# Kernel-feature attention: scores of two heads from the two halves of the partitions, and another hand-over in front of the stage

### Which function is being tuned?

```python
def _softmax_features(x, proj, is_query):
    d = x.shape[-1]
    xn = x * d ** (-0.25)
    u = jnp.einsum('bhnd,md->bhnm', xn, proj)
    diag = 0.5 * jnp.sum(jnp.square(xn), axis=-1, keepdims=True)
    if is_query:
        stab = jnp.max(u, axis=-1, keepdims=True)
    else:
        stab = jnp.max(u, axis=(-2, -1), keepdims=True)
    ratio = proj.shape[0] ** (-0.5)
    return ratio * (jnp.exp(u - diag - stab) + EPS)
...
h = _layernorm(x, ln1_g, ln1_b)
qkv = h.reshape(B, N, H, Dh).transpose(0, 2, 1, 3)
q_p = _softmax_features(qkv, proj, is_query=True)
k_p = _softmax_features(qkv, proj, is_query=False)
k_sum = jnp.sum(k_p, axis=-2)
d_inv = 1.0 / jnp.einsum('bhnm,bhm->bhn', q_p, k_sum)
ctx = jnp.einsum('bhnm,bhnd->bhmd', k_p, qkv)
attn = jnp.einsum('bhnm,bhmd,bhn->bhnd', q_p, ctx, d_inv)
```

### What does the change do?

Two heads of a chunk are scored in one step, each from its own 64 partitions of `FT` and of the projection, and into its own bank. Pair p + 1 is scored at steps 0, 2, 4, 6 and 7 of the ten steps of pair p, always into the first two banks; the first pair, which runs ahead of the others, alternates between four. Maxima, peaks and shifts go by pairs, the exponentials have room for four heads. The copies to `htp` and to `VF` are gone. The opening block no longer waits for its feature stores to land: ScalarE waits for them before the first exponential, and the block after the attention before it reads them. GpSimd places 34 columns of edges in the opening block instead of 40, and the `recycle` between the two blocks is left out.

```diff
-SCATTERED = (40, EC)
+SCATTERED = (34, EC)
...
                 sp.wait_ge(rested, NT)
+                sp.wait_ge(k.features_kept[0], BOTH * 3)
+                sp.wait_ge(k.features_kept[1], BOTH * 2)
                 send(sp, k.XN, rows_of(k.features), k.features_back)
...
-    kept = [k.sem(f"features_kept{i}") for i in range(2)]
+    kept = k.features_kept = [k.lasting_sem(f"features_kept{i}") for i in range(2)]
...
                     send(sp, rows_of(k.features)[:, 2 * i:2 * i + 2, :], HS[:, 2 * (i % 2):2 * (i % 2) + 2, :], kept[i % 2])
-                sp.wait_ge(kept[0], BOTH * 3)
-                sp.wait_ge(kept[1], BOTH * 2)
...
+    SC, G5, PAIRS = SC0, NT // 2, HEADS0 // 2
+    AHEAD = ((0, 0), (0, 2), (0, 4), (1, 1), (1, 2))
...
+        QE, KP, QT = sb("fav_QE", [PT, 4, NT, M0]), sb("fav_KP", [PT, NT, M0]), sb("fav_QT", [128, 2, 2, N])
+        CT1, OT, CX, eps = sb("fav_CT", [DH0 + 1, M0]), sb("fav_OT", [DH0 + 1, N]), sb("fav_CX", [128, 2, DH0 + 1]), sb("fav_eps", [128, 1])
...
+        place = lambda h: h % 4
+        score_bank = lambda p, g, i: (2 * (g % 2) if p == 0 else 0) + i
...
+                def score(p, g):
+
+                    if p > 0:
+                        pe.wait_ge(s["q"], 2 * G5 * p + 2 * g)
+                    elif g >= 2:
+                        pe.wait_ge(s["q"], 2 * (g - 1))
+                    for t in (2 * g, 2 * g + 1):
+                        for i in range(2):
+                            half = slice(DH0 * i, DH0 * (i + 1))
+                            mm = pe.matmul(U(score_bank(p, g, i))[:, t % 2, :], k.FT[half, p, t * PT:(t + 1) * PT],
+                                           k.proj[half, i, :], start=True, stop=True)
+                    mm.then_inc(s["u"], 1)
+
+                def turn_peaks(p):
+                    pe.wait_ge(s["peak"], 2 * p + 2)
+                    for i in range(2):
+                        mm = pe.transpose(PEAKS[:, i, :], pk[:, i:i + 1], k.ident[0:PT, 0:PT])
+                    mm.then_inc(s["peakT"], 1)
+
+                def spread_tops(p):
+                    pe.wait_ge(s["top"], p + 1)
+                    pe.matmul(TOP, k.ones[0:1, 0:PT], g1[:], start=True, stop=True).then_inc(s["spread"], 1)
...
+                for g in range(G5):
+                    score(0, g)
+                turn_peaks(0)
+                for p in range(PAIRS):
+                    more = p < PAIRS - 1
+                    pe.wait_ge(s["q"], 2 * G5 * (p + 1))
+                    for i in range(2):
+                        h = 2 * p + i
                         for g in range(G5):
-                            if not (last and j == 3):
-                                score(h + 1, (j + 1) % 4, g) if j < 3 else score_next(h + 1, g)
-                            turn_q(h, j, g)
-                            if g == 0:
-
-                                pe.wait_ge(s["top"], h + 1)
-                                pe.matmul(k.PS[0:PT, 7, 128:129], k.ones[0:1, 0:PT], g1[:], start=True, stop=True)\
-                                    .then_inc(s["spread"], 1)
-                            if before and g == 0:
+                            if more and (i, g) in AHEAD:
+                                score(p + 1, AHEAD.index((i, g)))
+                            if i == 0 and g == 0:
+                                spread_tops(p)
+                            turn_q(h, g)
+                            if h >= 1 and g == 0:
                                 turn_context(h - 1)
-                            if before and g == 1:
-                                pe.wait_ge(s["shift"], h + 1)
-                                attend(h - 1, j + 1)
-                            if before and g == 2:
+                            if h >= 1 and g == 1:
+                                pe.wait_ge(s["shift"], p + 1)
+                                attend(h - 1)
+                            if h >= 1 and g == 3:
                                 turn_output(h - 1)
-                        pe.wait_ge(s["vf"], h + 1)
-                        for t in range(NT):
-                            if t in (0, 4, 7):
-                                pe.wait_ge(s["kp"], G5 * h + {0: 3, 4: 4, 7: 5}[t])
-                            mm = pe.matmul(CTX, VF[:, t, :], KP[:, t, :], start=(t == 0), stop=(t == NT - 1))
-                        mm.then_inc(s["ctx"], 1)
-
-                def score_next(h, g):
-
-                    pe.wait_ge(s["q"], G5 * h + (g + 1))
-                    if g == 0:
-                        pe.wait_ge(s["copied"], next_pair[0])
-                    for i in range(2):
-                        t = 2 * g + i
-                        mm = pe.matmul(U[:, g % 2, i, :], htp[:, 0, t * PT:(t + 1) * PT], proj[:, 0, :],
-                                       start=True, stop=True)
-                    mm.then_inc(s["u"], 1)
-
-                next_pair = [None]
-
-                def score(h, j, g):
-
-                    pe.wait_ge(s["q"], G5 * h + (g + 1))
-                    if g == 0:
-                        pe.wait_ge(s["copied"], this_pair[0] + (j // 2 + 1))
-                    for i in range(2):
-                        t = 2 * g + i
-                        mm = pe.matmul(U[:, (5 * j + g) % 2, i, :], htp[:, j // 2, t * PT:(t + 1) * PT],
-                                       proj[:, j % 2, :], start=True, stop=True)
-                    mm.then_inc(s["u"], 1)
-
-                this_pair = [0]
-                for g in range(G5):
-                    score(0, 0, g)
-                next_pair[0] = 3
-                quad(0, True, False)
-                with pe.Fori(1, QUADS - 1) as q:
-                    this_pair[0], next_pair[0] = 2 * q, 2 * q + 3
-                    quad(4 * q, False, False)
-                this_pair[0] = 2 * (QUADS - 1)
-                quad(4 * (QUADS - 1), False, True)
+                        if more and i == 1:
+                            turn_peaks(p + 1)
+                        context(h)
...
+                def exps(p, g):
                     for i in range(2):
-                        t = 2 * g + i
-                        ins = act.activation(QE[:, j % 2, t, :], U[:, (5 * j + g) % 2, i, :], ACT.Exp, scale=SC,
-                                             bias=NB[:, j % 2, t:t + 1])
-                    ins.then_inc(s["q"], 1)
-
-                def keep_context(p):
-                    act.wait_ge(s["ctT"], p + 1)
+                        act.wait_ge(s["bias"], 2 * G5 * p + 2 * g + i + 1)
+                        h = 2 * p + i
+                        for t in (2 * g, 2 * g + 1):
+                            ins = act.activation(QE[:, place(h), t, :], U(score_bank(p, g, i))[:, t % 2, :], ACT.Exp, scale=SC,
+                                                 bias=NB[:, place(h), t:t + 1])
+                        ins.then_inc(s["q"], 1)
+
+                def keep_turned(h, g):
+                    n = G5 * h + g
+                    act.wait_ge(s["turned"], n + 1)
+                    act.activation(QT[:, h % 2, :, 2 * g * PT:(2 * g + 2) * PT],
+                                   k.PS[:, 2 + n % 2, 0:4 * PT].rearrange("p (m n) -> p m n", m=2),
+                                   ACT.Identity, bias=eps[:]).then_inc(s["qt"], 1)
+
+                def decay(h):
+                    act.wait_ge(s["shift"], h // 2 + 1)
+                    if h >= 1:
+                        act.wait_ge(s["kp"], G5 * h)
+                    act.activation(SK[:], RM[:, place(h), :], ACT.Exp, scale=SC, bias=NK[:, h % 2:h % 2 + 1])\
+                        .then_inc(s["decay"], 1)
+
+                def store_context(h):
+                    act.wait_ge(s["ctx"], h + 1)
+                    act.activation(CT1[:], CTX, ACT.Copy).then_inc(s["ct"], 1)
+
...
+                act.wait_ge(k.features_kept[0], BOTH * 3)
+                act.wait_ge(k.features_kept[1], BOTH * 2)
+                act.wait_ge(s["eps"], 1)
+                for g in range(G5):
+                    exps(0, g)
+                for p in range(PAIRS):
+                    for i in range(2):
+                        h = 2 * p + i
                         for g in range(G5):
-                            if not (last and j == 3):
-                                exps(h + 1, (j + 1) % 4, g)
-                            act.wait_ge(s["turned"], G5 * h + (g + 1))
-                            act.activation(QT[:, j % 2, :, 2 * g * PT:(2 * g + 2) * PT],
-                                           k.PS[:, 2 + (5 * j + g) % 2, 0:4 * PT].rearrange("p (m n) -> p m n", m=2),
-                                           ACT.Identity, bias=eps[:]).then_inc(s["qt"], 1)
+                            keep_turned(h, g)
+                            if h >= 1 and g == 0:
+                                keep_context(h - 1)
+                            if p < PAIRS - 1 and (i, g) in AHEAD:
+                                exps(p + 1, AHEAD.index((i, g)))
                             if g == 1:
```

(210 more changed lines are left out.)

28 lines of the change are left out of this document (1 added, 27 removed).

### What does the profiler show before the change?

The page is one execution under the profiler, slowest core; times in us unless marked ns, Lnnn a source line. Parts: engine busy times, 40 slices in busy tenths (PEclk is TensorE's granted clock), DMA queues, the critical chain, the costliest instruction groups (busy, mean ns, idle before and its releaser), DMA issues. The chain is left out here.

```text
span 1932.3 us, 19217 instructions
## 1 busy us (share of the span) xinstructions
PE 1668.4 (86%) x6394; PEld 1011.1 (52%) x6395; DVE 971.6 (50%) x1934; ACT 671.2 (35%) x1255; POOL 364.5 (19%) x310
## 2 busy tenths in 40 slices
PE   3969999699899996799994599997989799968698
PEld 2646666366565553466662366653433255735364
DVE  6635555799983224021111576646765544546222
ACT  2445555564332110111111234316765642322111
POOL 0577774000000000344431000000000000000354
PEclk9989999899999997899997799998988898979799
DMA  6210001200303333644436311010000100044654
GB/s 153 49 33 2 2 2 4 66 1 1 80 1 105 106 111 110 198 122 130 121 116 204 80 32 48 1 52 0 1 1 1 49 1 0 1 147 143 186 172 128
DMA packets 89438, 133.44 MB, mean 69 GB/s; under 512 B 49116, under 2 KB 61392, under 8 KB 89108
## 3 DMA queue, kind: packets, MB, share of 16 engines
q1 hardware_dynamic: 54446, 84.74, 15.0%
q0 software_dynamic: 34912, 47.66, 9.5%
HBM read 101.82 MB, written 34.03 MB: 70 GB/s over the span
## 5 line engine op out<-in xcount | busy, mean ns | idle before, releaser
L1572 POOL DMA_INDIRECT moe_ring<-normal_rows,LT x40 | 48.5, 1213 | 985.9 <-DVE LT L1515 938.4
L272 POOL DMA_INDIRECT edge_list<-KEY,EPOS x160 | 196.8, 1230 | 115.9 <-issue 56.8
L1634 PE MATMUL PS<-moe_W,moe_ring 128*125 x480 | 166.6, 498 | 3.0 <-ACT moe_ring L1696 3.0
L1656 PE MATMUL PS<-moe_W,moe_ring 128*125 x480 | 161.7, 487 | 2.1 <-ACT moe_ring L1706 2.1
L339 PE MATMUL PS<-dst_hot,src_hot 125*125 125x500 bf16 (+1 forms) x630 | 124.7, 356 | 20.2 <-DVE dst_hot L467 20.2
L806 PE MATMUL PS<-XN_layer,gcn_block 125*125 125x384 f32 x400 | 134.9, 494 | 0.0
L1634 PEld LDWEIGHTS PS<-moe_W,moe_ring 128*125 128x125 f32 x480 | 89.0, 192 | 60.8 <-issue 8.8
L1754 DVE TENSOR_TENSOR moe_ring<-PS,moe_ring 125x768 f32<-125x768 f32 x40 | 38.3, 958 | 160.7 <-PE PS L1656 160.7
L1656 PEld LDWEIGHTS PS<-moe_W,moe_ring 128*125 128x125 f32 x480 | 87.0, 188 | 57.4 <-issue 2.8
L339 PEld LDWEIGHTS PS<-dst_hot,src_hot 125*125 125x125 bf16 x630 | 84.2, 143 | 61.2 <-DVE dst_hot L467 23.7
L467 DVE TENSOR_SCALAR dst_hot<-iota_nodes,edge_ends 125x1250 bf16<-125x1250 f16 x210 | 114.8, 547 | 0.0
(11 more groups left out here) (365 smaller groups left out, 2898.2 us busy)
## 6 DMA issues: line engine op xcount, KB each, us to landing
moe_W<-in_L_ffn_w_fc SPq DMA_DIRECT2D x8, 1152.0 KB, 7.8
moe_W<-in_L_ffn_w_proj SPq DMA_DIRECT2D x8, 1152.0 KB, 14.3
moe_W<-in_L_ffn_W SPq DMA_DIRECT2D x8, 1152.0 KB, 11.0
normal_rows<-moe_rt_Z SPq DMA_DIRECT2D x20, 336.0 KB
front_YG<-y_rows SPq DMA_DIRECT2D x10, 672.0 KB
mixer_W<-in_L_mix_w_qkv SPq DMA_DIRECT2D x2, 2304.0 KB, 12.3
X<-in_x SPq DMA_DIRECT2D x5, 672.0 KB
gcn_features<-open_HS SPq DMA_DIRECT2D x5, 672.0 KB
```

The lines of the kernel that those rows point to most:

```text
L272: pool.indirect_dma_start(out=k.edge_list, out_offset=bass.IndirectOffsetOnAxis(ap=k.EPOS[:, c:c + 1], axis=0), in_=k.KEY[:, c:c + 1], in_ ...
L1634: mm = pe.matmul(k.PS[0:PT, 2 + j % 2, 0:F0], XT[:, c, :], W1[:, bass.ds(e, 1), c, :].rearrange("p o n -> p (o n)"), start=(c == 0), stop= ...
L1656: mm = pe.matmul(k.PS[0:PT, 5 + h, 0:HALF], GT[:, c, :], W2[:, bass.ds(e, 1), c, h * HALF:(h + 1) * HALF].rearrange("p o n -> p (o n)"), s ...
```

### How fast was the old version?

| | |
|---|---|
| median of three runs | 1934.11 us (1930.81 to 1935.25) |
| profiled execution: its time, its span | 1934.07 us, 1932.3 us |
| busy: TensorE, VectorE, ScalarE, GpSimd | 86%, 50%, 35%, 19% |
| last feature matmul of the opening ends | 119.2 us |
| 120 to 132 us: TensorE busy, granted clock | 0.00 of 12 us, 0.62 |
| 132 to 150 us: TensorE busy, granted clock | 15.16 of 18 us, 0.87 |
| 260 to 300 us: TensorE, VectorE, ScalarE, GpSimd busy | 38.87, 22.24, 22.09, 32.08 of 40 us |
| 260 to 300 us: granted clock | 1.00 |
| last attention instruction (VectorE) ends | 354.8 us |

### What happened to the run time?

| | before | after |
|---|---|---|
| median | 1934.77 us (six runs, 1930.81 to 1936.80) | 1919.15 us (six runs, 1916.97 to 1925.32) |
| profiled execution: time, span | 1934.07, 1932.3 us | 1916.97, 1915.2 us |
| first score | 132.8 us | 119.4 us |
| next block begins (VectorE) | 355.1 us | 334.5 us |
| from there to the end of the span | 1577.2 us | 1580.7 us |

What follows compares the result with a forecast made beforehand. TensorE was taken to pace the attention stage; about 20 us net from paired scoring and 11 us from an earlier start were to take some 30 us off, giving 1905 us, between 1896 and 1924.

Steps and rivals of the forecast that it cites:

- the gain inside the attention: Attention stage: pairing saves 21 us, head 1 scored early 4 more, minus 2.5 and 3; net about 20 us.
- The price of a score step: Attention scoring: halves running at the same time save about 4.3 of the 8.7 us of ten steps per head pair.
- The waits: Attention scoring: single score banks cost a few short waits, 3 us by estimate.
- The hand-over: Between opening block and attention: without barrier and feature copy, scoring begins near 122 instead of 132.8 us, 11 us gained.
- GpSimd as a floor: GpSimd's chain in the attention: 126 scatters from 121.5 us end at 320, edge words land near 324 us.
- The sum: End of the attention chain: near 324 instead of 355 us, some 30 us off.
- its slow end: Attention scoring: if the halves run one after the other, 20 us stay, near 1924 us; chance one in four.
- The still slower case: Attention scoring: halves serialise and steps expose maximum and exponential, some 3 us at 25 steps, 1946 us; chance of slower 0.03.

### Why was the prediction right in its mechanism and wrong in its size?

**What made the kernel faster.** Two heads' matmuls run at the same time in the two halves of TensorE's rows. With that alone taken back, each score reading all 128 partitions again, the kernel took 1933.3 us, no different from the kernel before (ratio 1.0001); with all matmuls in one half a score step took 1.92 us instead of 1.07. The shorter hand-over from the opening block to the attention is the second part: with the old one put back the kernel took 1925.1 us, 6.0 us more than the 1919.15 us of the change. So with the old hand-over the halves, in the new order by pairs, gained 8 to 10 us (ratio 0.9950), and the short hand-over with the new order but without the halves gained nothing: there the longer opening steps and head 0 ate the 12.6 us of earlier start.

**The step that failed: the gain inside the attention.** The prediction added up 25 us of saved scoring (21 in the stage, 4 in the opening), took off 2.5 us for the opening steps and 3 for waits, and had about 20 us left between the first score and the end of the attention. The profiles show 7.6: 222.0 us before, 214.4 after. The mechanism was right, two heads for the passes of one; three terms of the sum were too small or missing, and they follow.

**The price of a score step: undersized.** The prediction took a step of two heads at half of what it was, 0.87 us for 1.74. It measured 1.06 to 1.07 us: four passes of 0.215 us and 0.20 us where the height of the matmuls changes. The same 0.20 us showed with all matmuls in one half (1.92 us for eight passes), and the order within a step made no difference (less than 0.01 us, head by head). Over 25 steps that is 5 us less saved than the 21; with the later start of each step and the slower transpose behind it (0.09 and 0.05 us, at four steps of five) it is about 7.

**The clock: left out.** The prediction saw that opening steps for two heads leave VectorE and ScalarE in charge, but not that the granted clock would fall behind them. In the profile TensorE worked 3.40 of 6 us in the opening, and the granted clock then stood at 0.50, 1.2 GHz, from 130 to 147 us: head 0 took 18.9 us instead of 12.0. With idle gaps filled by matmuls that nobody reads the clock stayed at 1.00, head 0 took 14.5 us, and the whole kernel 1912.0 us (ratio 0.9891) instead of 1919.15, of which 3.8 us show at the end of the attention. The Trainium skill, "TensorE: Matmul & The Clock Gate", What's actually happening, says that the throttled state is the default and that activity releases it. The trace agrees in the changed kernel, where the clock fell behind the half idle opening and stayed full when the gaps were filled; it does not in the kernel with all scores in one half, where the clock stood at 0.50 from 122 to 136 us while TensorE was busy for all 14.00 us. The dip is not the same each time: a second profile of the same program had about 7 us of it, and its next block began at 331.9 instead of 334.5 us.

**The waits: undersized.** The prediction gave the single set of banks 3 us in all. At full clock head 0 is still 2.5 us longer than before, although it holds three double score steps (3.2 us) instead of five single ones (4.4 us at 0.87); two of its steps wait for exponentials. From 150 to 300 us TensorE waits 7.4 us by the trace (3.0 for exponentials, 2.3 for keys, 2.1 for issue) where it waited 2.6.

**The hand-over: right.** The prediction said that scoring would begin 11 us earlier, near 122 us, without GpSimd's scatters, the feature stores and the copy of a chunk in front of it. TensorE's idle time there went from 13.6 to 2.3 us, 11.3 us less. Scoring began at 119.4 us, since the opening itself ended 2.0 us earlier in this profile; that part is luck as far as the record shows.

**GpSimd as a floor: wrong, without effect.** The prediction had its last scatter end at 320 us, close to the end of the attention. It ended at 316 us, and the attention at 334.

**The sum.** The attention was to end near 324 us and ended at 333.9. The start gave 2 us more than said and the net inside the attention 12 us less. By an estimate from the rows, the 12 us are about 7 for the steps, 4.4 for the clock, 3 for waits in head 0 and 0.7 for the opening, less the 3 us that were set aside for waits; the waits of the later heads are nearly made up by small differences elsewhere, which were not taken apart.

**Behind the attention: not in the prediction, and open.** The next block begins 20.6 us earlier, but the medians differ by 15.6 us, and the rest of the program took 1577.2 us in the profile before and 1580.7 us after. In that pair the loss sits where the second layer's first block waits for a small load, 33.3 instead of 29.2 us. But a second profile of the changed kernel had 1586.2 us with a wait of 31.9, and across eight profiles the rest ran from 1574.8 to 1586.2 us, though its work is the same. So the variation from run to run is larger than the loss. Part of the loss may still belong to an earlier end of the attention: the four profiles with the next block before 340 us have a rest of 1579.4 us or more, three with it between 345 and 356 us 1577.2 or less, but one with it at 377 us has 1580.1. That was not settled.

The range of 1896 to 1924 us held the time; the gain of 30 us was twice the measured one. That the range held is partly luck: its slow end stood for halves that run one after the other, and they ran side by side. That case was also priced too low, at 1924 us: without anything side by side, each score reading all 128 partitions, the kernel took 1933.3 us. The still slower case, serial halves with some 3 us of exposed waits at each of 25 steps, did not come; 25 times 3 us are 75 us, so its 1946 us does not follow from its own terms.

### What carries over to other kernels?

When a contraction has half the rows, put two independent ones on the two halves (here into different banks), and count about 0.3 us for each group beside the halved passes: 0.2 us in it and 0.1 us around it. By this price few long groups should be better than many short ones, which no run here tried. When a change moves TensorE's work out of a stage that other engines pace, look at what its granted clock does in the stage behind; the price here, 4.4 us, was paid in the next 17 us, not in the gap itself. Read the gain of a stage at that stage's end, and check against the medians how much of it the rest of the program returns.

### What did the runs show of the hardware that was not expected?

- The order in which the matmuls of two halves are issued did not matter: alternating and head by head, a step took 1.06 to 1.07 us and ran in pairs 7 and 13 ns apart.
- A step of 64-row matmuls in one half alone is slower than the same number of full-height ones: 1.92 against 1.73 to 1.83 us at full clock. The passes are alike (0.215 us); the difference lies where the height changes.
- With the work in one half, the granted clock stood at 0.50 from 122 to 136 us although TensorE was busy for 14.00 of these 14 us. The half clock lasted until 161.3 us.
- Fourteen matmuls that nobody reads kept the granted clock at 1.00 and took 4.4 us off head 0; by the medians the whole kernel was 7.1 us faster (5.7 us when each is set against the kernel before that was measured beside it).
